# Skip term of a selective scan: from a vector add to a diagonal matrix product, with the read-out of y moved from VectorE to ScalarE

**Profiler page.** The page is one execution under the profiler, slowest core; times in us unless marked ns, Lnnn a source line. Parts: engine busy times, 40 slices in busy tenths (PEclk is TensorE's granted clock), DMA queues, the critical chain, the costliest instruction groups (busy, mean ns, idle before and its releaser), DMA issues. The chain is left out here.

```text
span 2615.5 us, 37175 instructions
## 1 busy us (share of the span) xinstructions
PE 1977.8 (76%) x15552; PEld 1225.0 (47%) x15552; DVE 1291.3 (49%) x1222; ACT 808.9 (31%) x1207; POOL 835.6 (32%) x440
## 2 busy tenths in 40 slices
PE   2779879759999999999497866767677767775032
PEld 1576666657777777777344422223222222221022
DVE  6345445431111111111442065799999999987803
ACT  2445445430000000000142124733543443334510
POOL 1334333310000000000000030388888888883300
PEclk9889889879999999999698877888888889888565
DMA  5899999985323131310300032567677768764699
GB/s 158 254 305 313 322 300 293 307 254 159 101 70 114 57 113 57 113 57 1 102 0 10 4 105 57 130 173 193 175 189 189 191 163 201 193 160 118 200 214 291
DMA packets 192649, 419.05 MB, mean 160 GB/s; under 512 B 18092, under 2 KB 143020, under 8 KB 181868
## 3 DMA queue, kind: packets, MB, share of 16 engines
q1 hardware_dynamic: 179820, 410.51, 55.5%
q10 hardware_dynamic: 12672, 6.29, 0.9%
HBM read 293.99 MB, written 121.96 MB: 159 GB/s over the span
## 5 line engine op out<-in xcount | busy, mean ns | idle before, releaser
L676 PE MATMUL ps<-mem 128*128 128x288 f16 x5376 | 653.8, 286 | 19.2 <-DMA mem<-depthwise_out 19.2
L676 PEld LDWEIGHTS ps<-mem 128*128 128x128 f16 x5376 | 501.7, 98 | 157.3 <-DMA mem<-depthwise_out 19.5
L1658 POOL TENSOR_TENSOR mem<-mem 128x1024 f32<-128x1024 f32 x192 | 468.7, 2450 | 96.3 <-ACT mem L1592 94.0
L1567 PE MATMUL ps<-mem 128*128 128x512 f32 x768 | 429.6, 691 | 23.3 <-POOL mem L1658 19.0
L500 PE MATMUL ps<-mem 56*96 56x240 f16 (+1 forms) x5184 | 307.3, 279 | 88.3 <-DMA mem<-base_phases 59.4
L1073 POOL TENSOR_TENSOR mem<-mem 128x1536 f16<-128x1536 f32 x16 | 50.8, 3181 | 1003.1 <-ACT mem L1053 1003.1
L500 PEld LDWEIGHTS ps<-mem 56*96 56x96 f16 x5184 | 296.9, 128 | 113.6 <-DMA mem<-base_phases 62.1
L1687 DVE TENSOR_TENSOR_SCAN mem<-mem,ps 128x1024 f32<-128x1024 f32 x144 | 335.8, 2332 | 26.6 <-issue 9.0
L716 DVE TENSOR_TENSOR mem<-mem 128x384 f32<-128x384 f32 x64 | 35.7, 558 | 610.6 <-ACT mem L730 610.6
L606 DVE TENSOR_TENSOR mem<-ps,mem 96x1024 f16<-96x1024 f32 x144 | 175.4, 1220 | 219.2 <-ACT mem L545 219.2
L1567 PEld LDWEIGHTS ps<-mem 128*128 128x128 f32 x768 | 163.5, 221 | 222.0 <-issue 127.0
(11 more groups left out here) (198 smaller groups left out, 1888.2 us busy)
## 6 DMA issues: line engine op xcount, KB each, us to landing
mem<-l_bc SPq DMA_DIRECT2D x480, 256.0 KB, 4.5
depthwise_out<-mem SPq DMA_DIRECT2D x108, 512.0 KB, 9.7
mem<-depthwise_out SPq DMA_DIRECT2D x32, 1664.0 KB, 10.7
mem<-base_phases SPq DMA_DIRECT2D x72, 448.0 KB
base_phases<-mem SPq DMA_DIRECT2D x56, 512.0 KB, 9.7
mem<-in_wd SPq DMA_DIRECT2D x72, 336.0 KB
mem<-l_planes SPq DMA_DIRECT2D x48, 252.0 KB
mem<-in_x SPq DMA_DIRECT2D x4, 2048.0 KB, 11.3
```

The lines of the kernel that those rows point to most:

```text
L676: ins = nc.tensor.matmul(ps[:, 2 * (i % 2) + h, 0:HALF], d, pw[rows, wa, k, HALF * h:HALF * h + HALF], start=(k == 0 and n == 0), stop=(k ...
L1567: ins = nc.tensor.matmul(py[:, a, :], ident, hh[:, n % 4, 512 * a:512 * a + 512], start=(n % N == 0), stop=(n % N == N - 1))
L1658: nc.gpsimd.tensor_tensor(hh[:, n % 4, :], hh[:, n % 4, :], cs[:, n % 4, :], ALU.mult).then_inc(hc_pool, 1)
```

**Starting point.**

| what | value |
|---|---|
| median of 3 runs | 2612.13 us |
| the profiled execution's own time | 2617.27 us |
| its span in the trace | 2615.5 us |
| busy in the span: PE, DVE, ACT, POOL | 1977.8, 1291.3, 808.9, 835.6 us |
| stretch 1740 to 2290 us (550.0 us): PE, DVE, ACT, POOL busy | 407.20, 526.18, 227.12, 472.17 us |
| granted TensorE clock, 2018.90 to 2023.00 us | 0.58 |
| granted TensorE clock, 2023.00 to 2030.00 us | 1.00 |
| `add_y` (L1692): count, median, first and last start | 12, 1198 ns, 1738.2 and 2348.2 us |
| exp written to PSUM by ScalarE, 128x1024 (L1606) | 1112 ns each |
| `keep_state` (L1592), 128x1 | 190 ns each |

**Computes.**

```python
def step(h, inp):
    d_t, x_t, b_t, c_t = inp
    h = jnp.exp(d_t[..., None] * A) * h + (d_t * x_t)[..., None] * b_t[:, None, :]
    y_t = jnp.einsum('bdn,bn->bd', h, c_t)
    return (h, y_t)
...
y = jnp.swapaxes(ys, 0, 1)
return y + x_in * D
...
proj = seq @ W_proj.T + b_proj
x_in = proj[..., :DIM]
delta = jax.nn.softplus(delta + dt_bias)
y = _selective_scan(x_in, delta, A, Bm, Cm, D)
out = y @ W_out.T + b_out
...
x = x + _L2_conv_ref(_gn(x), ...)
```

**Change tried.**

`d_diag`, one 128x128 matrix per tile with D on its diagonal, is made by ScalarE ahead of the loops. After b_bcast(3) of every chunk TensorE runs `skip`: D's diagonal matrix times the chunk of y's buffer (which holds x_in) starts the sum in PSUM, and the 16 accumulations go on top. ScalarE copies the finished sum out (`take_y`) in iteration n = 3 of the next chunk, behind keep_state(2), and `skip` waits for that copy. `times_d` and `add_y` are gone.

```diff
+            for t in range(NT):
+                nc.scalar.activation(d_diag[:, t], ident, ACT.Copy, scale=cols[:, 5 * t + 3:5 * t + 4])
...
             def accumulate(t, j, n):
                 wait_times_c(pe, t, j, n)
-                if n == 0:
-                    pe.wait_ge(yadd, j + (NCH * t + 1))
                 for a in range(2):
                     ins = nc.tensor.matmul(py[:, a, :], ident, hh[:, n % 4, 512 * a:512 * a + 512],
-                                           start=(n % N == 0), stop=(n % N == N - 1))
+                                           start=False, stop=(n % N == N - 1))
                 ins.then_inc(ysum, 1)
+
+            def skip(t, j):
+                pe.wait_ge(y_out, j + (NCH * t + 1))
+                for a in range(2):
+                    nc.tensor.matmul(py[:, a, :], d_diag[:, t], y[:, t, bass.ds(j * CH + 512 * a, 512)], start=True, stop=False)
...
                     if n + 1 in VECTOR_STATES:
                         b_bcast(t, j, n + 1)
+                    if n == 2:
+                        skip(t, j)
                     if n >= 2 or not first:
                         accumulate(t, j, n - 2)
...
-            def times_d(t, h):
-                act.wait_ge(dx_done, 2 * t + h + 1)
-                nc.scalar.activation(half_of(y[:, t], h), half_of(y[:, t], h), ACT.Copy, scale=cols[:, 5 * t + 3:5 * t + 4]).then_inc(yd_done, 1)
+            def take_y(t, j, dst):
+                act.wait_ge(ysum, count(t, j, 0) + 4)
+                nc.scalar.copy(dst, py).then_inc(y_out, 1)
...
+                    if n == 3 and first and t:
+                        take_y(t, 0, halves(y[:, t - 1, HW - CH:HW]))
+                    if n == 3 and not first:
+                        take_y(t, j, halves(y[:, t, bass.ds((j - 1) * CH, CH)]))
...
-                if t == 0:
-                    times_d(0, 1)
...
-            def add_y(t, j, s, h):
-                dve.wait_ge(ysum, count(t, j, 0) + 4)
-                dve.wait_ge(yd_done, h)
-                V.tensor_tensor(s, py, s, ALU.add).then_inc(yadd, 1)
...
-                    if n == 1 and first and t:
-                        add_y(t, 0, halves(y[:, t - 1, HW - CH:HW]), 2 * t)
-                    if n == 1 and not first:
-                        add_y(t, j, halves(y[:, t, bass.ds((j - 1) * CH, CH)]), 2 * t + 1 + last)
```

More of the change, by code:

```diff
@@ L1252, in layer2 @@
     hs = ar.take(N_STATE)
+    d_diag = ar.take(NT, 128)
     bc_d = nc.dram_tensor("l2_bc", [B, 2 * N_STATE, HW], F32).ap()
@@ L1488, in layer2 @@
     dx_done = sem("l2_dx_ready")
-    yd_done = sem("l2_skip_ready")
     bsum = sem("l2_b_broadcast")
@@ L1499, in layer2 @@
     carried = sem("l2_state_carried")
-    yadd = sem("l2_y_added")
+    y_out = sem("l2_y_in_sbuf")
     N = N_STATE
@@ L1642, in _ @@
                 chunk(t, NCH - 1, last=True)
+            take_y(NT - 1, NCH, halves(y[:, NT - 1, HW - CH:HW]))
         @block.gpsimd
@@ L1662, in _ @@
             V = nc.vector
-            for s, k in ((scan_done, 2), (carried, 2), (ysum, 4), (yadd, 1), (hc_pool, N)):
+            for s, k in ((scan_done, 2), (carried, 2), (ysum, 4), (y_out, 1), (hc_pool, N)):
                 dve.sem_inc(s, k)
@@ L1721, in _ @@
                 chunk(t, NCH - 1, last=True)
-            add_y(NT - 1, NCH, halves(y[:, NT - 1, HW - CH:HW]), 2 * NT)
     ar.at = at
```

**Effect.** Slower: a run takes 1.3% more time than it did.

The changed kernel takes 2651.12 us, the median of 4 runs (2643.91 to 2660.56), against 2614.89 us before (2611.53 to 2618.3, 4 runs). The ratio is 1.0131, with a 95% interval of 1.0101 to 1.016: slower, by 36 us between the two medians and by 34 us as the ratio gives it (26 to 42 us by its interval). The profiled execution took 2656.26 us and spans 2654.5 us.

The account below looks back on a forecast made before the run. VectorE was taken to bound layer 2's loops, busy 526 of 550 us. Eleven boundaries at a 4.0 us stall less the 1.2 us add gave +31 us, less 2 for `times_d`, +29: 2641 us, range 2626 to 2654.

Parts of the forecast that it names:

- the accumulation behind skip: At each chunk boundary on TensorE: accumulate(0) after skip takes 1.9 us at the full clock.
- That TensorE's order holds the broadcast back: At chunk boundaries, skip and accumulate(0) stand ahead of b_bcast(4), so product 4 starts at about 7.5 us after scan 2.
- That one stall per boundary is made and then worked off: Later accumulations take 2.5 us per state against VectorE's 3.5, so TensorE catches up: one stall per chunk.
- The size of the stall: Before product 4 at each of 11 chunk boundaries, VectorE stands still for some 4.0 us.
- An accumulation wholly at the low clock: If accumulate(0) also runs at the low clock, the boundary stall is about 5.2 us and the time 2654 us.
- The gain of the add: VectorE loses `add_y`, 1.20 us at each of 11 chunk boundaries, 13 us; `times_d` leaving ScalarE saves about 2 us.
- The other side: TensorE keeps full clock through the boundary: skip 1.9 us, stall 2.2, time 2619 us, not slower; faster 0.04, same 0.05.

**Why the prediction was right.**

The prediction said 2641 us within 2626 to 2654, slower with a chance of 0.91. The kernel took 2651.12 us against 2614.89 us before, a ratio of 1.0131 (1.0101 to 1.016). The direction and the cause were right and the median fell inside the range, 3 us below its upper end; two of the four runs (2656.26 and 2660.56 us) lie above it. One term was too small, the accumulation behind skip.

**The main cause.** ScalarE's copy of y stands behind scan 2 of the next chunk, TensorE's skip product waits for that copy, and the broadcast of B for state 4 stands behind skip and the accumulation of state 0 in TensorE's order. VectorE, the engine that bounds the loops, therefore waits before its product for state 4 at each of the 11 chunk boundaries: 51.0 us ahead of its products in the changed kernel, 47.0 of them at these 11 places, against 3.3 us in all before. With the copy alone moved one iteration earlier that wait was 16.9 us and the kernel took 2620.22 us, ratio 0.9999 (0.9983 to 1.0016). With y copied by VectorE behind scan 1 and the skip products kept, the wait was 7.2 us and the time 2621.6 us.

**That TensorE's order holds the broadcast back: right.** With the broadcast of state 4 put ahead of skip, the wait of VectorE's products fell to 2.3 us, and the scans waited 30.0 us for the accumulation in its place; 2629.15 us. The Trainium skill, "TensorE: Matmul & The Clock Gate", section "Step-by-step: what each phase is for", says that matmuls stay in program order and only weight loads are pulled ahead. The trace agrees: the broadcast ran at 1810.83 us, behind skip and the accumulation, though what it needed, scan 2, had ended at about 1803.4.

**That one stall per boundary is made and then worked off: right.** The wait is 47.7 / 11 = 4.3 us per boundary on average, and the 11 boundaries alone have 3.51 to 5.20 us each. The other six of the 17 waits before a product are short: the longest, 1.07 us, stands in the very first chunk, which the prediction did not count.

**The size of the stall: too small.** The prediction had 4.0 us: skip at 3.1 to 3.8 us, the accumulation of state 0 at 1.9. It named the low clock for skip, and rightly: behind 2.8 us of idle time the granted clock was 0.50 (1.2 GHz) and skip took 3.77 us. But the accumulation behind it still had part of the low clock: 1.88 to 2.82 us at the 11 boundaries, 2.4 on average. That is the term that was mis-sized. Skip began a little earlier than reckoned, 1.3 us after scan 2 in place of 1.5 at nine of the 11, which gave some of it back; at 4.3 in place of 4.0 us the stall makes 11 x 0.3 = 3 us. An accumulation wholly at the low clock had been named for the upper end of the range, 2654 us; what it measured lies between the two cases. The rest of the gap between 2641 and 2651 us is the kernel before, which took 2614.89 us in these runs where the sum had started from 2612.13; 2.3 us more of scans that wait directly behind their own product; and the scatter of the changed kernel's own runs, 2643.91 to 2660.56 us. As a difference the forecast was +29 us, which lies inside the measured interval of 26 to 42 us.

**The gain of the add: right.** Eleven adds of 1.2 us left VectorE. The 2.2 us that a scan waited for its decay between chunks 0 and 1 of the first tile, because ScalarE was multiplying half a tile by D, had been put at about 2 us of gain, and they are gone as well: the longest such wait is now 0.7 us, and their sum fell from 8.7 to 6.6 us.

**The other side: its stall as priced, its time not.** The prediction put a TensorE that holds its full clock through the boundary at a stall of 2.2 us and a time of 2619 us, 7 us over the kernel before. With filler products in TensorE's idle time skip took 1.98 us and the accumulation 1.88, and the stall was 2.0 us per boundary. Yet that kernel took 2630.78 us, ratio 1.0043 (1.0018 to 1.0067), and its loops took 13.4 us more than before. The stall of 2.0 us is more than the 1.2 us of the add, which makes 11 x 0.8 = 8.8 us, and the fillers themselves cost a wait of 4.4 us in the very first chunk; these two alone give 13.2 us. In the changed kernel nothing keeps the clock up.

**What the skip product itself costs.** With the two products left out, and with them the skip term, the wait before VectorE's products was still 28.8 us and the time 2632.54 us, ratio 1.0059 (1.0034 to 1.0084). The late read-out alone makes over half of the new wait (25.5 of 47.7 us). In the loops' time it makes 13.8 of the 36.5 us, since the 13.2 us of the adds are saved in both.

**What to carry to other kernels.**

Work that leaves the bounding engine must be placed in time as well as on an engine: here an add of 1.2 us became a chain of copy, product and accumulation of about 7 us that began one scan later, and the same ScalarE copy one iteration earlier took the loss away (ratio 0.9999). Before adding to an in-order queue, list what stands behind the new instruction and when each is wanted; here product 4 was due 3.5 us after scan 2, and the chain had it ready only after about 8. And where the rows show the low clock behind TensorE's idle time, price the first work there at it and part of the next as well: here skip took 3.77 us and the accumulation behind it up to 2.82, against 1.98 and 1.88 us at the full clock.

**What the runs showed of the hardware.**

More work on TensorE made the kernel faster: twenty short products per chunk, whose results nobody reads, took it from 2651.12 us (ratio 1.0131) to 2630.78 us (ratio 1.0043). At the granted clock of 1.00 skip took 1.98 us and the accumulation behind it 1.88; at 0.50 skip took 3.77 us, and the accumulation up to 2.82.

The same 128x1024 float32 copy out of PSUM took 1012 ns on ScalarE and 1200 ns on VectorE (medians of 12 each). The Trainium skill, "VectorE: DVE Perf Modes", section "Specifications", places ScalarE closer to PSUM and VectorE closer to SBUF; the two medians agree with it, though no run here separates the distance from the engines' own rates.

A slow product is not always a dear one: at a granted clock of 0.51 skip took 3.65 us and was nearly free once it started one scan earlier (ratio 1.001, 0.9998 to 1.0023).
